# ScalarE makes the powers of the FFN weights' quotients two instructions earlier

## The diff under test

The instruction that makes `powers` from `ffn_q`, with its wait for the quotients (`qw_p`), moves from behind the copy of `deltaT` to ahead of `silu_x(1)`. It is still one instruction on 128 x 1120 elements. Nothing else is changed.

```diff
             act.copy(small_T[:, :], dA_ps[1][:, 0:4 * STATES + 3 * HALVES + DI]).then_inc(moved_small, 1)
             act.wait_ge(moved_small, 1)
+            act.wait_ge(qw_p, 1)
+            step_of(act, powers[:, 0:WQ], ffn_q).then_inc(qw_s, 1)
             silu_x(1)
             act.wait_ge(turned_delta, 1)
             act.copy(deltaT[:, :, :].rearrange("p c e -> p (c e)"), dA_ps[0][:, :]).then_inc(moved_deltaT, 1)
-            act.wait_ge(qw_p, 1)
-            step_of(act, powers[:, 0:WQ], ffn_q).then_inc(qw_s, 1)
             silu_x(0)
             act.preload_act_table_set("softplus")
```

## The program it belongs to

```python
xn = layernorm(x)                                    # x: [16, 256, 128]
x_in, z = split(xn @ in_proj_w.T)                    # 256 channels each: two halves of 128
x_in = silu(conv4(x_in) + conv_b)
delta_in, B, C = split(x_in @ x_proj_w.T)            # 256, 16, 16
delta = softplus(delta_in @ dt_proj_w.T + dt_proj_b)
h = exp(delta * A) * h + delta * B * x_in            # scan over 256 steps, 16 states
mamba = ((sum_s h * C) + D * x_in) * silu(z) @ out_proj_w.T

def fp4(v):                                          # blocks of 16
    scale = max(max|v| / 6, 1e-12)
    return GRID[searchsorted(MID, |v / scale|)] * sign(v) * scale
g, y = fp4(xn) @ fp4(w_gate).T, fp4(xn) @ fp4(w_up).T    # 352 hidden
ffn = fp4(silu(g) * y) @ fp4(w_down).T
out = x + mamba + ffn
```

## Baseline

| | |
|---|---|
| time, median of 3 runs | 78.81 us (78.8 to 79.44) |
| the profiled execution's own time | 78.95 us |
| its span on the slowest core | 77.1 us (76.6 to 77.1) |
| PE busy | 68.1 us (88%) |
| DVE busy | 67.2 us (87%) |
| ACT busy | 58.3 us (76%) |
| POOL busy | 57.1 us (74%) |
| chain that ended last | PE 32%; DVE 30%; ACT 19%; issue 10%; DMA 5% |

### Its profile

How to read it: one execution, slowest core, us unless ns; L and a number is a source line. 1 busy time by engine, 2 the same in 40 slices (tenths; PEclk the granted TensorE clock), 3 DMA queues, 4 the chain that set the end, 5 groups by cost and what they waited for, 6 DMA issues and landing times.

```text
span 77.1 us, 1542 instructions; the slowest of 8 cores (76.6 to 77.1 us)
## 1 busy us (share of the span) xinstructions
PE 68.1 (88%) x583; PEld 46.7 (61%) x584; DVE 67.2 (87%) x100; ACT 58.3 (76%) x100; POOL 57.1 (74%) x40
## 2 busy tenths in 40 slices
PE   2999699799999969989996997999997799999940
PEld 2334348324345426678763675889986599996930
DVE  0077999989999999899999999999999999999640
ACT  6009666997599999989839999987999998763000
POOL 5940029189699899999999999999999999360000
PEclk9999999999999999999999999999999999999999
DMA  0789990000145999997997000039500000000003
GB/s 3 224 179 242 365 418 34 0 0 0 38 52 95 308 340 299 261 327 174 325 258 280 29 8 0 0 113 238 195 6 0 0 0 8 0 0 0 0 19 117
DMA packets 5250, 9.56 MB, mean 124 GB/s; under 512 B 1526, under 2 KB 3292, under 8 KB 5116
## 3 DMA queue, kind: packets, MB, share of 16 engines
q1 hardware_dynamic: 4700, 9.46, 41.5%
q10 hardware_dynamic: 544, 0.02, 0.4%
HBM read 8.07 MB, written 1.41 MB: 123 GB/s over the span
## 4 chain that ended last, share of the span: by engine, by line
PE 32%; DVE 30%; ACT 19%; issue 10%; DMA 5%; DVEq 0%
PE turn_ps L820 8%; ACT dA_ps L369 8%; DVE hs L638 8%; ACT hT L376 6%; DVE conv_x L576 5%; DMA x_sb<-in_L_attn_x 5%; PE q_ps L996 4%; PE q_ps L991 3%; PE q_ps L879 3%; PE q_ps L843 3%; PE y_ps L843 2%; DVE q_ps L247 2%; DVE dbx L625 2%; DVE ffn_scale L247 2%; ACT L439 2%
## 5 line engine op out<-in xcount | busy, mean ns | idle before, releaser
L638 DVE TENSOR_TENSOR_SCAN hs<-dA_ps,dbx 128x512 f32<-128x512 f32 x30 | 34.9, 1206 | 0.6 <-ACT dA_ps L369 0.2
L791 POOL TENSOR_TENSOR dbx<-u,b_rows 128x1024 f32<-128x1024 f32 x13 | 30.8, 2404 | 0.1
L369 ACT ACTIVATE dA_ps<-dt,A_col 128x510 f32<-128x510 f32 x30 | 20.7, 700 | 2.0 <-DVE hs L638 1.9
L820 PE MATMUL turn_ps<-ident,hs 128*128 128x128 f32 x112 | 16.0, 285 | 1.2 <-ACT hT L376 1.0
L376 ACT COPY hT<-turn_ps 128x512 f32<-128x512 f32 x28 | 15.3, 597 | 1.4 <-PE turn_ps L820 1.4
L820 PEld LDWEIGHTS turn_ps<-ident,hs 128*128 128x128 f32 x112 | 14.1, 195 | 3.3 <-ACT hT L376 2.3
L248 POOL TENSOR_TENSOR fp_quotients<-fp_values,ffn_scale 128x1120 f32<-128x1120 f32 x1 | 2.1, 2101 | 6.3 <-DVE ffn_scale L246 6.3
L885 PE MATMUL q_ps<-ident 128*128 128x512 f32 x6 | 5.3, 1052 | 1.5 <-POOL ident L736 1.5
L537 DVE BATCH_NORM_STATS2 stats<-x_sb 128x6 f32<-128x128 f32 x4 | 0.9, 281 | 4.4 <-DMA x_sb<-in_L_attn_x 4.4
L879 PE MATMUL q_ps<-xnT,inT 128*128 128x512 f32 x8 | 4.1, 609 | 0.7 <-ACT xnT L394 0.7
L843 PE MATMUL y_ps<-hT,c_diag 128*32 128x128 f32 x128 | 4.4, 278 | 0.2 <-DMA c_diag<-c_diag_dram 0.2
(11 more groups left out here) (151 smaller groups left out, 136.2 us busy)
## 6 DMA issues: line engine op xcount, KB each, us to landing
b_rows<-bc_rows_dram SPq DMA_DIRECT2D x9, 512.0 KB, 7.9
c_diag_dram<-c_diag SPq DMA_DIRECT2D x1, 1024.0 KB, 5.8
c_diag<-c_diag_dram SPq DMA_DIRECT2D x1, 768.0 KB, 5.5
b_rows<-bc_rows_dram SPq DMA_DIRECT2D x2, 256.0 KB, 6.3
x_sb<-in_L_attn_x SPq DMA_DIRECT2D x1, 256.0 KB, 3.6
in_nat<-in_L_attn_in_proj_w SPq DMA_DIRECT2D x1, 256.0 KB, 4.0
dtw_nat<-in_L_attn_dt_proj_w SPq DMA_DIRECT2D x1, 256.0 KB, 4.9
xp_nat<-in_L_attn_x_proj_w SPq DMA_DIRECT2D x1, 256.0 KB, 5.1
```

What stands on the lines that cost most here:

```text
L369: act.activation(cols(dA_bank(m)[:, :]), cols(dt[:, half, :]), ACT.Exp, scale=A_col[:, half, s:s + 1]).then_inc(exp_done, 1)
L638: dve.tensor_tensor_scan(out=hs[n % 3][:, TOK * j:TOK * j + TOK], data0=dA_bank(m)[:, :], data1=dbx[n % 3][:, j, :], initial=0.0, op0=ALU. ...
L791: pool.tensor_tensor(dbx[n % 3][:, 2 * p:2 * p + 2, :], u[:, half, :].unsqueeze(1).broadcast_to([P, 2, TOK]), b_rows[:, SG * sg + 2 * p:SG ...
L820: last = pe.transpose(turn_ps[q % 2][:, o * P:o * P + P], cols[:, 4 * q + o, :], ident[:, :])
```

## Forecast, written ahead of the run

The prediction took the delay of silu of half 1 to pass through TensorE's products into ScalarE's queue: 78.81 + 0.86 for the delay - 0.05 slack - 0.1 small waits = 79.5 us, range 79.1 to 79.85.

## Measured

New time over old: 1.0035, so close to no change.

| | before | after |
|---|---|---|
| time, median of 22 runs each | 78.98 us | 79.25 us |
| ratio, 95% interval | | 1.0035 (1.0019 to 1.0051) |
| the profiled execution's own time | 78.95 us | 79.13 us |
| its span on the slowest core | 77.1 us | 77.3 us |
| ACT busy | 58.3 us | 58.4 us |

The change costs 0.35%, about 0.28 us. Work on ScalarE is the same; what changed hands is the chain, from VectorE to ScalarE and TensorE.

A forecast was written before the change was run, and what follows sets the result against it.

The forecast's parts named there:

- Silu of half 1 would be 0.86 us later and would hold TensorE: ScalarE to TensorE: powers ahead delay this silu 0.86 us, filling about 0.2 us idle; TensorE's first x_in product waits for it.
- The products then run with no gap, so the second softplus is also 0.86 us later: TensorE's delta, B and C products run without gap, ending near 20.87 us; ScalarE's second softplus starts about 0.86 us later.
- ScalarE's queue has 0.05 us of slack at the second exponential of the next step: ScalarE's exponentials: the chain joins in the second, the first ends about 0.05 us earlier; only that much delay is absorbed.
- A further 0.1 us lost to small waits: Behind the gate's table load: no later wait absorbs the delay fully; 0.1 us is taken off for small ones.
- The earlier powers end no wait on the chain: GpSimd gets the powers about 1.3 us earlier and stops overlapping VectorE's product u; neither ends a wait on this chain.
- The other side: Gate stage: earlier GpSimd work frees VectorE and TensorE, so the queue recovers the delay; about 78.8 us, not slower.

## Afterwards

### Why the prediction was partly right: the direction and the range held, the size did not

**The main cause.** The change puts the instruction `powers` ahead of the silu of half 1, the second 128 channels of `x_in`. It takes 1.05 us of ScalarE, of which only 0.14 us falls into time that ScalarE had idled before. This silu releases the first of TensorE's six products on `x_in`, so that product starts 0.89 us later on the same core (14.88 against 14.25 us, with its data 0.26 us earlier). 0.37 us of it is taken up at once, by a wait that TensorE had anyway for the silu of half 0, and 0.08 us behind it; 0.43 us arrives at the table load ahead of the gate, from where both kernels run alike to the end. With half of the powers ahead, the first product was 0.42 us late, the table load was not late, and the kernel took 79.06 us, a ratio of 0.9994 to before (0.9972 to 1.0016). With the whole piece behind the silu of half 1 and ahead of the copy of the folded dt weights it took 79.01 us, 1.0004 (0.9976 to 1.0032). The change as made took 79.25 us, 1.0035 (1.0019 to 1.0051). What costs is the part of the delay of silu of half 1 that exceeds a wait TensorE had anyway.

**The forecast and its range.** 79.5 us was forecast, with a range of 79.1 to 79.85, and 79.25 us was measured. The time lies in the range in part by luck. The forecast counted from 78.81 us, the median of three runs of before; over 22 runs before took 78.98. Seen from 78.81 the range stood for a loss of 0.29 to 1.04 us, and the measured loss is 0.28 us.

**Silu of half 1 would be 0.86 us later and would hold TensorE.** Right: 0.89 us at the first product. Of the idle time 0.14 us was filled, where about 0.2 us was forecast.

**The products then run with no gap, so the second softplus is also 0.86 us later.** This step failed. In the trace of before the four instructions of the first two delta products took 2.26 us, against 1.88 us for the next four of the same kind: the second product stood 0.38 us waiting for silu of half 0. That silu did not move with the change, as it also waits for VectorE's last convolution tap: in before the tap ended near 15.5 us and the silu started at 15.54, and with the powers gone from ahead of it it starts at the same time. The delay was 0.52 us at the last pair of products and 0.51 us at the softplus behind it. The span from first to last product had been read as busy because both ends of it were rows; the row between them, longer than its like, was not compared. When one more copy was put ahead of silu of half 1, the wait was used up: on a core at full clock all of its 0.58 us arrived.

**ScalarE's queue has 0.05 us of slack at the second exponential of the next step.** Right in kind and nearly in size: 0.08 us.

**A further 0.1 us lost to small waits.** Not there: the last addition starts 47.01 us behind the table load in both kernels. The sum that the trace supports is 0.89 - 0.37 - 0.08 = 0.44 us on one core, beside the 0.7 us that was forecast.

**Time against trace.** The time rose by 0.35% (78.98 to 79.25 us, interval 0.19% to 0.51%), somewhat less than 0.43 us would give (0.54%). The time is that of the slowest core, and what a stretch waits for last differs from core to core. In the profiled execution before, four cores had the gate's table load 18.89 or 18.90 us behind the reduction over the normalized input, the others 19.04, 19.11, 19.43 and 19.51 us. In after six of the eight cores have 19.31 or 19.32, the other two 19.49 and 19.68. The mean over the cores rose by 0.30 us, not by 0.43. On the two cores of before with 19.11 and 19.04 the chain runs through the loads of the output or the dt weights and the folding behind them, and then through the powers; there the change takes the powers out of the chain, and up to 19.31 us the loss is 0.2 to 0.3 us. That this makes up the whole difference was not tested.

**The earlier powers end no wait on the chain.** Right in its outcome: the product u, VectorE's dt times `x_in`, fell from 1.59 to 0.69 us, and VectorE then waited 0.96 us for TensorE. In before the chain that ended last did run through this product, which was held for 1.38 us, but ScalarE's queue was only 0.08 us behind it. In the change, with GpSimd's first step of the rounding held until the last convolution tap, u took 1.28 us and the table load stayed at 19.31 us; the time, 79.52 us and a ratio of 1.0064 (1.0028 to 1.0099), is too wide to add to it.

**The other side: earlier work of GpSimd lets the queue recover the delay in the gate stage, about 78.8 us.** It did not happen: from the table load on there is no difference.

### What to carry to other kernels

An instruction that moves ahead of one that another engine waits for costs its length, less the idle time it fills, less the waits the released engine has further on for something that did not move; look for these by comparing the length of equal groups of instructions (2.26 against 1.88 us here). A piece cut to the size of that wait can be free: with half of the powers ahead the table load came 18.85 us behind the reduction, against 18.89 in before, and the ratio of the times was 0.9994 (0.9972 to 1.0016). And an engine that is made faster while the chain runs past it only waits longer, as VectorE did here for 0.96 us.

### What the runs showed of the hardware

The granted clock of TensorE fell behind a pause that was only a little longer. In the change TensorE stood idle 0.98 to 1.40 us ahead of its first product on x_in, and no core's clock fell in the products that follow. With one more copy ahead of that silu it stood 1.46 to 1.72 us on four cores, whose clock stayed, and 1.91 to 2.01 us on the four others, whose clock went to half (1.2 of 2.4 GHz) within 2 us after the pause. On one of these the four instructions that take 1.88 us took 3.26 us, and its span was 79.7 against 77.2 us. A delay of 0.58 us so cost 2.1 us in the time (81.34 against 79.25 us). The Trainium skill (TensorE: Matmul & The Clock Gate, What's actually happening) says that a hardware monitor sets the share of clock pulses by how busy the array has been recently; the trace agrees, with a clock of 0.50 after the longer pause. That the length of the pause decided it was not tested by itself. One of the twelve executions with the powers behind silu of half 1, of 80.43 us and without a trace, also had a core with a clock of 0.978, while in the traced one TensorE stood only 0.31 to 0.52 us ahead of its first product.
